# Residual and normalisation in slot order in an expert layer, with indirect stores of the rows

**Trace summary.** The page is one execution under the profiler, slowest core; times in us unless marked ns, Lnnn a source line. Parts: engine busy times, 40 slices in busy tenths (PEclk is TensorE's granted clock), DMA queues, the critical chain, the costliest instruction groups (busy, mean ns, idle before and its releaser), DMA issues. The chain is left out here.

```text
span 1453.9 us, 29372 instructions
## 1 busy us (share of the span) xinstructions
PE 1365.8 (94%) x9361; PEld 1208.4 (83%) x9362; DVE 897.5 (62%) x1901; ACT 657.4 (45%) x1206; POOL 728.9 (50%) x661
## 2 busy tenths in 40 slices
PE   7996799999999993999989999999999989999997
PEld 3454688888888883777779999999999978999997
DVE  5788553332323324677588888888888854566656
ACT  4554433333333332666554453453443525555553
POOL 6663177645540004230059887987887958140400
PEclk9998799999999997999999999999999999999999
DMA  5111434422200004210043365465464486465450
GB/s 170 48 42 59 149 109 141 185 98 101 101 14 14 14 11 144 64 58 1 1 131 95 93 189 136 146 185 138 145 189 134 147 268 242 158 218 188 158 199 33
DMA packets 112544, 171.50 MB, mean 118 GB/s; under 512 B 6401, under 2 KB 97665, under 8 KB 106337
## 3 DMA queue, kind: packets, MB, share of 16 engines
q1 hardware_dynamic: 103456, 156.27, 33.4%
q0 software_dynamic: 3408, 9.31, 2.3%
q10 hardware_dynamic: 5616, 5.11, 1.0%
HBM read 115.22 MB, written 55.44 MB: 117 GB/s over the span
## 5 line engine op out<-in xcount | busy, mean ns | idle before, releaser
L2109 PE MATMUL comb_psO<-hand_parts,comb_eh 128*128 (+1 forms) x1024 | 198.4, 292 | 0.5 <-DVE hand_parts L1523 0.5
L1774 ACT ACTIVATE disp_raw<-disp_psL 128x512 f32<-128x512 f32 x128 | 76.6, 598 | 197.9 <-PE disp_psL L1686 111.3
L2109 PEld LDWEIGHTS comb_psO<-hand_parts,comb_eh 128*128 128x128 f32 x1024 | 157.3, 190 | 0.8 <-issue 0.7
L1686 PE MATMUL disp_psL<-disp_ph,hand_xh 128*128 (+1 forms) x512 | 147.9, 289 | 0.8 <-DVE disp_e L1959 0.8
L1084 DVE TENSOR_TENSOR moe_hs<-moe_psH,moe_act_a 128x512 f32<-128x512 f32 x78 | 50.2, 686 | 158.9 <-PE moe_psH L978 140.5
L1686 PE MATMUL disp_psL<-disp_ph,hand_xl 128*128 (+1 forms) x512 | 145.1, 283 | 0.0
L1686 PE MATMUL disp_psL<-disp_pl,hand_xh 128*128 (+1 forms) x512 | 145.0, 283 | 0.0
L2228 DVE TENSOR_TENSOR comb_el<-comb_psT,comb_eh 128x512 fp32r<-128x512 f32 x128 | 88.0, 688 | 92.1 <-ACT comb_eh L2143 90.2
L2109 PE MATMUL comb_psO<-hand_parts,comb_el 128*128 (+1 forms) x512 | 144.6, 282 | 0.0
L1710 PE MATMUL disp_psS<-disp_e,last_x 128*128 128x256 f32 x512 | 133.0, 382 | 3.9 <-POOL disp_e L1868 3.9
L1185 POOL DMA_INDIRECT lin_yg<-sorted_y,table_place x32 | 32.0, 999 | 191.3 <-POOLq L896 143.3
(11 more groups left out here) (287 smaller groups left out, 3900.7 us busy)
## 6 DMA issues: line engine op xcount, KB each, us to landing
logits<-disp_raw SPq DMA_DIRECT2D x64, 512.0 KB, 4.0
hand_e<-logits SPq DMA_DIRECT2D x32, 1024.0 KB, 6.6
w_raw<-in_w SPq DMA_DIRECT2D x8, 2048.0 KB, 7.8
disp_wt<-in_w_slot SPq DMA_DIRECT2D x16, 1024.0 KB, 9.8
w_raw<-in_w SPq DMA_DIRECT2D x8, 1024.0 KB, 10.5
slot_y<-disp_slots SPq DMA_DIRECT2D x64, 128.0 KB, 3.2
disp_bt<-in_b_slot SPq DMA_DIRECT2D x15, 512.0 KB, 4.8
comb_y_in<-slot_y SPq DMA_DIRECT2D x3, 2048.0 KB, 10.6
```

The costliest lines, as they stand in the source:

```text
L1686: last = nc.tensor.matmul(psL[p][:, b, :], xp[:, kd, t * P:(t + 1) * P], pp[:, half, kd, :].rearrange("p a n -> p (a n)"), start=b % 2 == ...
L1774: nc.scalar.activation(raw[mc % 4][:, half * 2:half * 2 + 2, :], psL[l_bank[mc]][:, half * 2:half * 2 + 2, :], ACT.Copy).then_inc(copied, 1)
L2109: last = nc.tensor.matmul(psO[j % 2][:, 0:D], ep[s % EB][:, i, :], yp[:, bass.ds(odd, 1), ch * D:(ch + 1) * D].rearrange("p a d -> p (a d) ...
```

**Starting point.**

| | us |
|---|---|
| median of 3 runs | 1456.51 (1454.82 to 1458.73) |
| profiled execution, its own time | 1456.06 |
| its span | 1453.9 |
| TensorE (PE) busy in the span | 1365.8 (94%) |
| PE busy between 220 and 545, in the experts | 324.88 of 325.00 |
| VectorE (DVE) busy there | 99.07 |
| GpSimd (POOL): start of the last weight split | 413.5 |
| DVE residual addition of one tile (L1376), mean | 0.474 |
| DVE statistics of one tile (L1382), mean | 0.419 |
| granted clock 545 to 560, 560 to 570, 570 to 580, 580 to 590 | 1.00, 0.57, 0.50, 0.73 |

**Reference program.**

```python
x = _layernorm(x + _L0_attn_ref(x))
# router
route = softmax(x @ router_w + router_b); max_prob = max(route); max_ind = argmax(route)
# each row goes through one expert
h = x @ w1[e]; a, g = split(h, 2)
y = silu(a) * g @ w2[e]              # for the rows with max_ind == e
x = _layernorm(x + y * max_prob)
# linear attention
q, k, v = split(x @ W, 3); q = elu(q) + 1; k = elu(k) + 1
...
```

**Change tried.** The router also works out, in slot order, the row that each slot entry belongs to (`dest`; unused entries get spare rows behind the 4096) and its probability (`share`, through three bf16 parts in a second set of 32 matmuls). Behind the second product VectorE adds y times the share to the gathered rows of x1, in two additions from two halves of a PSUM bank, and takes statistics; it makes a root for each four slots; ScalarE normalises, and GpSimd stores the rows with an indirect transfer to x2_rows in row order. The second product takes the high and low part of the weights in one matmul of 512 columns, and the low part of the hidden values in one of 256. The load of the linear weights and of the first eight tiles is issued in the expert block; the linear stage loads rows and transposes them at once.

```diff
+    def issued(self, q):
+
+        return (SLOTS - q + 3) // 4
+
+    def put_back(self, pool, slot, out_dram):
+
+        q = slot % 4
+        pool.wait_ge(self.landed[q], 16 * (self.issued(q) + slot // 4))
+        self.nc.gpsimd.indirect_dma_start(out_dram, bass.IndirectOffsetOnAxis(self.route["dest"][:, slot:slot + 1], 0),
+                                          self.rows(slot), None).then_inc(self.landed[q], 16)
+
+    def wait_put_back(self, eng):
+
+        for q in range(4):
+            eng.wait_ge(self.landed[q], 2 * 16 * self.issued(q))
...
+            pe.wait_ge(tables_ready, 8)
+            for t in range(NT):
+                last = nc.tensor.matmul(psP, rows1[:, t // TG, :, t % TG], shares[:, t // TG, :, t % TG], start=t == 0, stop=t == NT - 1)
+            last.then_inc(counted, 1)
+            keep_turning(nc, c, psX[1][:, 0, 0, :], 4)
...
-            link(v.tensor_copy(route["expert"][:], sexp[:]))
+            link(v.tensor_copy(route["expert"][:], sexp[:]),
+                 v.reciprocal(route["prob"][:], tmp[:]))
+            link(v.tensor_copy(part[0][:], route["prob"][:]))
+            link(v.tensor_tensor(left[:], route["prob"][:], part[0][:], ALU.subtract))
+            link(v.tensor_copy(part[1][:], left[:]))
+            link(v.tensor_tensor(part[2][:], left[:], part[1][:], ALU.subtract))
+            for a in range(2):
+                v.tensor_tensor(shares[:, :, a * NCOL:(a + 1) * NCOL, :], slots1, over_r(part[a][:], NCOL), ALU.mult).then_inc(tables_ready, 1)
             dve.wait_ge(counted, 3)
             link(v.tensor_copy(token_p[:], psI[:, 0:NCOL]))
-            v.scalar_tensor_tensor(route["token"][:], psI[:, NCOL:], float(P), token_p[:], ALU.mult, ALU.add).then_inc(tables_ready, 1)
+            v.scalar_tensor_tensor(route["token"][:], psI[:, NCOL:2 * NCOL], float(P), token_p[:], ALU.mult, ALU.add).then_inc(tables_ready, 1)
+            v.tensor_tensor(shares[:, :, 2 * NCOL:, :], slots1, over_r(part[2][:], NCOL), ALU.mult).then_inc(tables_ready, 1)
             v.tensor_scalar(route["buffer"][:], route["expert"][:], 1, None, ALU.bitwise_and)
-            v.reciprocal(route["prob"][:], tmp[:])
+            dve.wait_ge(tables_ready, 8)
+            link(v.tensor_tensor(unused[:], psI[:, 2 * NCOL:], spare[:], ALU.mult))
+            link(v.tensor_tensor(unused[:], spare[:], unused[:], ALU.subtract))
+            v.tensor_tensor(route["dest"][:], unused[:], route["token"][:], ALU.add)
+            dve.wait_ge(counted, 4)
+            link(v.tensor_copy(route["share"][:], psP[:, 0:NCOL]))
+            link(v.tensor_tensor(route["share"][:], route["share"][:], psP[:, NCOL:2 * NCOL], ALU.add))
+            v.tensor_tensor(route["share"][:], route["share"][:], psP[:, 2 * NCOL:], ALU.add)
...
-        self.hi2 = m.sb("hi2", [P, 2, FK * D], F32R)
-        self.lo2 = m.sb("lo2", [P, 2, FK * D], F32R)
+        self.both2 = m.sb("both2", [P, 2, 2, FK * D], F32R)[:]
+        self.hi2, self.lo2 = self.both2[:, :, 0, :], self.both2[:, :, 1, :]
...
+class Early:
+
+
+    PIECES = 4
+    TILES = TB // PIECES
+
+    def __init__(self, nc, ctx, x, x_at, rows_dram, w_dram):
+        m = Scope(nc, ctx, "early")
+        self.x, self.w_dram = x, w_dram
+        self.rows = rows_dram[0:NT * P, :].rearrange("(t p) d -> p t d", p=P)
+        self.w_raw = nc.alloc_sbuf_tensor_at("early_w_raw", [P, KD, 3 * D], F32, offset=x_at + 4 * 2 * TB * D)
+        self.w_loaded = m.sem("w_loaded")
+        self.piece_loaded = [m.sem(f"piece_loaded{i}") for i in range(self.PIECES)]
+        self.batch_loaded = [m.sem(f"batch_loaded{i}") for i in range(B - 1)]
+
+    def load_weights(self, sp):
+
+        sp.dma_start(self.w_raw[:], self.w_dram.rearrange("(k p) f -> p k f", p=P)).then_inc(self.w_loaded, 16)
+
+    def load_piece(self, sp, i):
+
+        part = slice(i * self.TILES, (i + 1) * self.TILES)
+        sp.dma_start(self.x[:, part, :], self.rows[:, part, :]).then_inc(self.piece_loaded[i], 16)
+
+    def load_batch(self, sp, b):
+
+        part = slice(b * TB, (b + 1) * TB)
+        sp.dma_start(self.x[:, part, :], self.rows[:, part, :]).then_inc(self.batch_loaded[b - 1], 16)
+
+    def wait_tile(self, eng, t):
+
+        eng.wait_ge(self.piece_loaded[t // self.TILES] if t < TB else self.batch_loaded[t // TB - 1], 16)
...
@@ -943,6 +1030,11 @@
                 sp.wait_ge(gathered[q], 32)
             for e in range(2, NE):
                 w.load(sp, e)
+            sp.wait_ge(w.split, 4 * NE)
+            early.load_weights(sp)
+            gathers.wait_put_back(sp)
+            for i in range(early.PIECES):
+                early.load_piece(sp, i)
 
         @block.gpsimd
         def _(pool):
@@ -951,7 +1043,11 @@
                 gathers.issue(pool, slot)
             for e in range(2, NE):
                 w_free = pool.value_load(route["ends"][0:1, e - 2:e - 1], min_val=1, max_val=SLOTS)
-                w.divide(pool, e, ((g_ready, w_free), (yo_ready, w_free)))
+                w.divide(pool, e, ((g_ready, w_free), (y_raw, w_free)))
+            for t in range(SLOTS):
+                pool.wait_ge(normed, t + 1)
+                gathers.put_back(pool, t, x2_dram)
+            gathers.wait_put_back(pool)
...
-                    wait(pe, yo_ready, t)
-                    first = True
+                    wait(pe, added, 2 * t)
                     for k in range(FK):
                         if k % (FK // 2) == 0:
                             pe.wait_ge(hl_ready, 2 * t + (k // (FK // 2) + 1))
-                        for hpart, wpart in ((hh, w.hi2), (hh, w.lo2), (hl, w.hi2)):
-                            last = nc.tensor.matmul(psY[:, 0:D], hpart[:, k, :],
-                                                    wpart[:, bass.ds(b, 1), k * D:(k + 1) * D].rearrange("p a f -> p (a f)"),
-                                                    start=first, stop=k == FK - 1 and hpart is hl)
-                            first = False
+                        cols = slice(k * D, (k + 1) * D)
+                        nc.tensor.matmul(psY[:], hh[:, k, :], w.both2[:, bass.ds(b, 1), :, cols].rearrange("p a h f -> p (a h) f"),
+                                         start=k == 0, stop=False, skip_group_check=True)
+                        last = nc.tensor.matmul(psY[:, D:2 * D], hl[:, k, :],
+                                                w.hi2[:, bass.ds(b, 1), cols].rearrange("p a f -> p (a f)"),
+                                                start=False, stop=k == FK - 1, skip_group_check=True)
                     last.then_inc(y_raw, 1)
...
+            def norm(t, place, roots):
+                act.wait_ge(rooted, roots)
+                nc.scalar.activation(gathers.rows(t), gathers.rows(t), ACT.Identity, bias=drop[:, place:place + 1],
+                                     scale=rstd[:, place:place + 1]).then_inc(normed, 1)
...
-                t = s - 2
-                if live(t):
-                    act.wait_ge(y_raw, t + 1)
-                    wait(act, stored[q % 2], before(t, q % 2, 2))
-                    nc.scalar.activation(yo[q % 2][:], psY[:, 0:D], ACT.Copy).then_inc(yo_ready, 1)
                 t = s - 1
...
+                t = s - 6
+                if live(t):
+                    norm(t, (q + 2) % 4, i if q >= 2 else i - 1)
+
+            quads(act, step)
+            norm(4 * WHOLE - 1, 3, WHOLE)
+            for n in range(REST):
+                norm(4 * WHOLE + n, 4 + n, WHOLE + (2 if n == REST - 1 else 1))
...
+            def root(n, first, count, place):
+                links = [0]
+
+                def link(*steps):
+                    links[0] += len(steps)
+                    for ins in steps:
+                        ins.then_inc(chain, 1)
+                    dve.wait_ge(chain, n * NORM_LINKS + links[0])
+
+                at = slice(place, place + count)
+                norm_steps(v, link, stats[:, first:first + count, :], mean[:, at], rstd[:, at], var[:, at], tmp[:, at], magic[:, at])
+                v.scalar_tensor_tensor(drop[:, at], mean[:, at], -1.0, rstd[:, at], ALU.mult, ALU.mult).then_inc(rooted, 1)
...
+                t = s - 2
+                if live(t):
+                    share = route["share"][:, bass.ds(t, 1)]
+                    dve.wait_ge(y_raw, t + 1)
+                    v.scalar_tensor_tensor(gathers.rows(t), psY[:, 0:D], share, gathers.rows(t), ALU.mult, ALU.add).then_inc(added, 1)
+                    dve.wait_ge(added, 2 * t + 1)
+                    v.scalar_tensor_tensor(gathers.rows(t), psY[:, D:2 * D], share, gathers.rows(t), ALU.mult, ALU.add).then_inc(added, 1)
                 t = s - 1
                 if live(t):
                     for h in range(2):
+                        if h == 1 and live(s - 2):
+                            dve.wait_ge(added, 2 * s - 2)
                         dve.wait_ge(hh_ready, 2 * t + (h + 1))
                         v.tensor_tensor(hl[:, halves[h], :], psHT[:, halves[h], :], hh[:, halves[h], :].bitcast(F32),
```

(157 more changed lines are left out.)

39 lines of the change are left out of this document (18 added, 21 removed).

**Predicted.** TensorE was taken to bound the kernel except in the passage from experts to linear stage. Passage, second product, routing and linear stage summed as 1456.5 - 7 - 4 + 2 - 1 = 1446.5 us, between 1438 and 1455.

**Outcome.** Slower: a run takes 2.0% more time than it did.

The changed kernel takes 1485.65 us (1479.76 to 1493.92, 9 runs) against 1455.87 us before (10 runs): ratio 1.0205, interval 1.0178 to 1.0233. It is slower by about 30 us, where 1446.5 was forecast. The nine runs spread over 14 us, those of the kernel before over 6.6.

What follows compares the result with a forecast made beforehand.

Steps and rivals of the forecast that it cites:

- The strongest way to the slower side: Expert stage: VectorE's root delays the gated product, TensorE waits 0.5 us or more per tile; near 1465 us; slower: 0.09.
- The second product: Expert tiles: eight steps of each matmul width make 2.8 us against 2.88; 3 to 5 us saved in 39 tiles.
- The routing: Before the first expert tile: 32 more small matmuls at 5.0 us replace 34 of 38 turns; start about 2 us later.
- The passage to the linear stage: Last expert product to first transposition: a chain near 14 us where 20.9 stood, minus 7 us.
- The rest of the root that was running when the product ended: Passage to the linear stage: VectorE still on the root of slots 36 and 37, about 1.5 us more.
- addition to normalisation: Passage, last tile: two additions and statistics 1.4 us, then root and normalisation 4.15 us.
- the store: Passage to the linear stage: indirect store of the last tile, 3.7 us, taken from the gather.
- the load: Passage to the linear stage: load of the first rows after the store, 3 us, an estimate.
- The linear stage: Linear stage: loses vector work that TensorE hardly waited for, minus 1 us.

**Why the prediction was wrong.**

**The main cause.** The change put the small operations of the normalisation root (19 VectorE instructions on 4 elements, operands in SBUF) beside GpSimd's weight splits. Where such an instruction with both inputs in SBUF met a running split, it ended with it, within 0.1 us. One of them took 8.69 us in place of 0.16, one root 21.6 us in place of 3.4, and TensorE waited 20.0 us in four places for the gated product that stood behind it. The expert stage grew from 374.2 to 404.6 us; against the 4.2 us that the wide product gives back that is a loss of 34.6 us in the profiled execution, which ran 7.5 us longer than the median: 20.0 in those waits, 4.3 more in short waits before the next tile's matmuls (5.4 against 1.1 before), and the rest, about 10 us by difference and so an estimate, in work at a granted clock that had fallen (0.59 from 263 to 273 us, 0.78 from 303 to 313, 0.88 from 383 to 393, where 1.00 is usual). With one operand of each root instruction moved to PSUM, the kernel took 1459.8 us in place of 1485.7, though its root had six instructions more. With the splits cut to 4 columns and the root left as it is, it took 1453.7 us, and TensorE did not wait for the gated product. So it is the meeting of the two, and neither alone.

The Trainium skill states this rule on the page "SBUF — State Buffer", section "Who interferes with whom": VectorE and GpSimd share a port pair by an exclusive lock, held for the whole instruction, and a VectorE instruction with two SBUF inputs contends with a GpSimd instruction that reads SBUF. The traces agree for the two-input instructions, with the 8.69 us as the number. They also show a single-input integer `tensor_scalar` of the root, SBUF to SBUF, held for 4.17 us; the same section says that `tensor_scalar` can enter a 2-port mode and contend.

**The step that failed.** The prediction said that GpSimd's work and VectorE's fit beside TensorE's because there is room: GpSimd's last split starts at 413.5 us, VectorE is busy for 99 of 325 us. It treated the engines as independent: it put the wait of a VectorE instruction for a running split at nothing, without a reason, and asked only whether VectorE itself has too much to do. That wait measured up to 8.69 us for one instruction and stretched one root to 21.6 us. The strongest way to the slower side that it gave named the right victim, the gated product behind the root, but for the wrong reason (the root's length) and in the wrong shape (0.5 us or more in each tile): with the splits away, the same root cost no wait. In the expert stage of the kernel before it could not be seen, since VectorE's operations beside the splits read their first input from PSUM. But the same trace shows it in the first layer, on a VectorE instruction of 8 elements with two SBUF inputs: it takes 0.17 us in the median of 32, and 1.01 us where it started beside a GpSimd subtraction of 1.0 us and ended with it (VectorE, then GpSimd):

```profile
12.33 1.01 DVE L468 SCALAR_TENSOR_TENSOR att_negmax<-att_mx,att_negmax 128x8 fp32r<-128x8 f32 x1 [0.28 <-ACT att_negmax L380]
```

```profile
12.28 2.03 POOL L268 TENSOR_TENSOR att_xm<-att_xT,const_headmask 128x512 f32<-128x512 f32 x2
```

The prediction could have priced the meeting from these rows: a wait up to the length of the GpSimd instruction, and the splits are up to 9 us long.

**The second product: right.** A gain of 3 to 5 us was forecast. In the kernel before with this part alone, the expert stage went from 374.2 to 370.0 us, and the whole by a ratio of 0.9975.

**The routing: too small.** Forecast 2 us, measured 6.4 (25.7 to 32.1 us from logits to the first expert matmul). The first set of 32 matmuls, 120 columns wide in place of 80, went from 5.0 to 7.2 us, and was taken as unchanged; the second set also took 7.2 us and was priced at 5.0. These two differences, 2.2 us each, make up the miss. With the second set left out of the kernel with the root in PSUM, 4.6 us of the stretch came back. The granted clock was 0.50 from 170 to 190 us, the lower level, so the added columns were paid at that clock; what that means shows in the 512-column matmuls of the linear stage, which follow each other at 0.43 us where the granted clock is 0.50 and at 0.23 us where it is 1.00.

**The passage to the linear stage: right in sign, half in size.** From the last expert product to the first transposition, 14 us were forecast where 20.9 stood; TensorE's gap was 15.7, then 1.9 more behind the split of the linear weights. To the first key product it took 21.2 us against 24.8, a gain of 3.6 and not 7. The rest of the root that was running when the product ended (0.8 us; 1.5 were estimated, from no row), addition to normalisation (598.0 to 603.3) and the store (603.56 to 606.10, 2.5 us and not 3.7) came as forecast or better. The term that missed is the load: 3 us forecast, 6.85 measured from its issue at 606.10 to the first transposition at 612.95. The load itself is not the reason: the four loads, issued from 606.1 to 607.5 us, landed after 2.7 to 4.3 us each, the last by about 612. All engines began the next block together at 612.9, though the first transposition needs only the first load; the forecast had nothing for this. Whether the block's end waits for the loads was not tested.

**The linear stage: too small to tell.** Forecast 1 us of gain. From the first key product to the end it took 871.0 and 871.4 us in the two kernels that normalise in the linear stage, and 867.9 to 872.9 in the five with the change, so the runs differ among themselves by more than the term. TensorE's waits for the outputs there were 5.6 us before and 5.8 us with the change, so they did not shrink.

Without the meeting of root and splits the balance is small: -4.2 (product) +6.4 (routing) -3.6 (passage) is -1.4 us by the traces, and with the splits cut short the changed kernel took 1453.7 us against 1456.7 before. So the forecast of 1446.5 would have been some 7 us too low even without it, by the routing (4.4) and the passage (3.4).

**What to carry to other kernels.**

Before small VectorE work is moved into a stage, look at what GpSimd does there, and for how long one of its instructions runs: free time on both engines says nothing if VectorE's instructions take both inputs from SBUF, and a chain of dependent small operations can meet the wait at every link. One slow instance of a small instruction elsewhere in the trace can show the wait before the change is made. Reading one operand from PSUM took 26 us of loss away here; cutting GpSimd's instructions into sixteenths took 7 between the medians, with intervals that touch. And a part of a stage that runs at the lower clock should be priced by rows of that clock, columns included.

**What the runs showed of the hardware that was not expected.**

The time that a VectorE instruction loses has nothing to do with its own size: 4 elements waited 8.69 us. With the splits in sixteenths VectorE got one root link in for each piece, 0.65 us a link beside subtractions of 0.69 us, and the pieces themselves took no longer than without it; but one link took 3.34 us, longer than any one piece. VectorE instructions with one input in PSUM went on beside the splits at their usual times: an addition of 256 elements took 0.48 us, the statistics, with their one input in SBUF, 0.42.

The held single-input instruction had started at 242.34 us, before the cast (242.86) whose end it met, while GpSimd issued an indirect gather (241.91 to 242.86). In the kernel with the splits cut to 4 columns the same instruction started during such an issue too, took 0.38 us in place of 0.17 and ended with it, at 241.59. So an issue can hold it as well, by these two cases; but the two instructions just before it took 0.16 and 0.17 us within the same issue there, and why they were not held is open.

The second product showed that a matmul of 512 columns (406 ns) in place of two of 256 (283 ns, following at 0.12 us) saves about 0.1 us in eight. And the longest wait was paid for beyond its end: TensorE did nothing between 250 and 263 us, the granted clock was 0.52 there, so at the lower level, 1.2 GHz, for nearly all of it, and 0.59 in the 10 us behind it.
